# Loading the value weights beside the first x tiles of a transformer-layer kernel, and the order of its first stage

## What was changed

The value weights are issued once tile 0 of x has landed, and no longer once tile 4 has. The waits of SyncE on landed weights ahead of tiles 6, 7 and 9 are gone, and `ones` and `mask` are loaded behind tile 6. The identity has a semaphore of its own, which is all that TensorE's first transpose waits for. In `stage_a` two value parts of tile 0 stand ahead of the transpose of tile 2, and four more (of tiles 1, 2 and 0) ahead of that of tile 3. The rest of the list is also in another order.

```diff
 def stage_a(T, K, V, W, Q, N, S, A, X):
-
     S(0)
     S(1)
     A(0)
+    T(0)
+    A(1)
     S(2)
-    T(0)
+    T(1)
+    W(0, 0)
+    W(0, 1)
+    A(2)
     S(3)
-    A(1)
-    A(2)
-    T(1)
+    T(2)
+    W(1, 0)
+    W(1, 1)
+    W(2, 0)
     A(3)
+    W(0, 2)
+    T(3)
+    W(3, 0)
     S(4)
-    T(2)
-    T(3)
-    W(0, 0)
-    W(1, 0)
-    W(2, 0)
-    S(5)
-    W(3, 0)
-    S(6)
+    W(3, 1)
     A(4)
-    W(0, 1)
-    W(1, 1)
-    A(5)
     W(2, 1)
-    T(4)
-    W(3, 1)
-    W(0, 2)
-    W(1, 2)
-    W(2, 2)
     W(3, 2)
     V(0)
+    W(2, 2)
+    W(1, 2)
+    S(5)
+    S(6)
     V(1)
+    T(4)
     S(7)
     V(2)
+    A(5)
     V(3)
     V(4)
     T(5)
...
     Q(0)
-    V(12)
+    V(13)
     X(0)
+    X(1)
     Q(1)
-    V(13)
-    X(1)
+    N(0)
     V(14)
-    N(0)
+    N(1)
     V(15)
-    N(1)
...
@@ sync
         for i in range(4):
             y.dma_start(xst[0].ap()[:, i * 512:(i + 1) * 512],
                         dx[0:128, i * 512:(i + 1) * 512]).then_inc(x0_in[i], 16)
+            if i == 1:
+                y.dma_start(ident.ap(), dident).then_inc(ident_in, 16)
         x_load(1)
-        y.dma_start(ident.ap(), dident).then_inc(const_in, 16)
+        x_load(2)
+        x_load(3)
+        x_load(4)
+        x_load(5)
+        x_load(6)
         y.dma_start(ones.ap(), dones).then_inc(const_in, 16)
         y.dma_start(mask.ap(), dmask).then_inc(const_in, 16)
-        for t in range(2, 6):
-            x_load(t)
-        y.wait_ge(wv_in[3], 16)
-        x_load(6)
         x_load(7)
-        y.wait_ge(wk_in[0], 16)
...
         x_load(8)
-        y.wait_ge(wk_in[2], 16)
         x_load(9)
         x_load(10)
+        x_load(11)
+        x_load(12)
+        x_load(13)
...
@@ gpsimd
+        q.wait_ge(x0_in[3], 16)
+        q.dma_start(wv[0].ap(), dwv[0]).then_inc(wv_in[0], 16)
+        q.dma_start(wv[1].ap(), dwv[1]).then_inc(wv_in[1], 16)
+        q.dma_start(wv[2].ap(), dwv[2]).then_inc(wv_in[2], 16)
+        q.dma_start(wv[3].ap(), dwv[3]).then_inc(wv_in[3], 16)
         q.wait_ge(x_in[4], 16)
-        for i in range(4):
-            q.dma_start(wv[i].ap(), dwv[i]).then_inc(wv_in[i], 16)
-        for g in range(G):
-            if g == 2:
-                q.wait_ge(x_in[1], 32)
-            q.dma_start(wk[g].ap(), dwk[g]).then_inc(wk_in[g], 16)
+        q.dma_start(wk[0].ap(), dwk[0]).then_inc(wk_in[0], 16)
+        q.wait_ge(x_in[5], 16)
+        q.dma_start(wk[1].ap(), dwk[1]).then_inc(wk_in[1], 16)
+        q.wait_ge(x_in[1], 32)
+        q.dma_start(wk[2].ap(), dwk[2]).then_inc(wk_in[2], 16)
+        q.dma_start(wk[3].ap(), dwk[3]).then_inc(wk_in[3], 16)
@@ tensor
         def norms_k(i):
+            if i == 0:
+                e.wait_ge(const_in, 32)
...
-        e.wait_ge(const_in, 48)
+        e.wait_ge(ident_in, 16)
         stage_a(transpose_x, keys, values, ...)
```

More of the change, by code:

```diff
@@ L88, in stage_a @@
     T(7)
-    K(0, 2)
     S(9)
     A(8)
+    K(0, 2)
+    A(9)
+    S(10)
+    V(7)
+    T(8)
     K(0, 3)
-    S(10)
     S(11)
-    T(8)
     S(12)
-    A(9)
     K(1, 0)
+    A(10)
     S(13)
-    V(7)
+    S(14)
     T(9)
-    A(10)
+    A(11)
     V(8)
-    A(11)
     K(1, 1)
@@ L109, in stage_a @@
     K(1, 2)
+    T(11)
     A(13)
-    T(11)
-    S(14)
+    V(10)
+    T(12)
+    K(1, 3)
+    A(14)
+    T(13)
     S(15)
[L114 to L117, removed]
     K(2, 0)
@@ L120, in stage_a @@
     V(11)
-    T(13)
+    T(14)
+    V(12)
+    T(15)
     K(2, 1)
-    T(14)
     K(2, 2)
-    T(15)
     K(2, 3)
@@ L433, in bankb @@
         return psb[:, b * 1024:(b + 1) * 1024]
-    const_in, tab_in, tab2_in, tab3_in, sc_in, eps_done = sems(
-        nc, "const_in", "tab_in", "tab2_in", "tab3_in", "sc_in", "eps_done")
+    ident_in, const_in, tab_in, tab2_in, tab3_in, sc_in, eps_done = sems(
+        nc, "ident_in", "const_in", "tab_in", "tab2_in", "tab3_in", "sc_in", "eps_done")
     x0_in = sems(nc, *(f"x0_in{i}" for i in range(4)))
@@ L516, in sync @@
         x_load(8)
-        y.wait_ge(wk_in[2], 16)
         x_load(9)
         x_load(10)
+        x_load(11)
+        x_load(12)
+        x_load(13)
         y.dma_start(cosT[0].ap()[:, 512:1024], dcos[:, 512:1024]).then_inc(tab2_in, 16)
         y.dma_start(sinT[0].ap()[:, 512:1024], dsin[:, 512:1024]).then_inc(tab2_in, 16)
-        for t in range(11, 15):
-            x_load(t)
+        x_load(14)
         y.dma_start(cosT[1].ap(), dcos[:, 1024:2048]).then_inc(tab3_in, 16)
```

## The program it belongs to

```python
# x: (4, 2048, 2048) f32; T, M, D, G, H = 2048, 2048, 128, 4, 4
def _layernorm(x, axis=-1, eps=1e-5): ...
def attn(x, w_aq, w_ak, w_av, w_ao):
    q = einsum('bim,ghmd->bghid', x, w_aq)
    k = einsum('bim,gmd->bgid', x, w_ak)
    v = einsum('bim,gmd->bgid', x, w_av)
    q, k = rope(q), rope(k)
    s = einsum('bghid,bgjd->bghij', q * D**-0.25, k * D**-0.25)
    p = softmax(s - 1e30 * causal_mask)
    o = einsum('bghij,bgjd->bghid', p, v)
    return einsum('bghid,ghdm->bim', o, w_ao)
def ffn(x, wq_gate, s_gate, wq_up, s_up, wq_down, s_down):   # int32 weights, zero point 128
    return qlinear(silu(qlinear(x, wq_gate, s_gate)) * qlinear(x, wq_up, s_up), wq_down, s_down)

x = x + attn(_layernorm(x), ...)
x = x + ffn(_layernorm(x), ...)
```

## The kernel as it stood

| what | value |
|---|---|
| time, median of 3 runs | 1346.55 us (1346.25 to 1348.36) |
| the profiled execution: its time | 1348.53 us |
| its span on the slowest core (core 5) | 1347.0 us |
| spans of the 8 cores | 1340.4 to 1347.0 us |
| TensorE (PE) matmuls busy | 1307.3 us, 97% of the span |
| VectorE (DVE) busy | 989.4 us, 73% |
| ScalarE (ACT) busy | 691.9 us, 51% |
| moved by DMA | 145.31 MB, mean 108 GB/s |

### One profiled run, no edit

How to read it: one execution, slowest core, us unless ns; L and a number is a source line. 1 busy time by engine, 2 the same in 40 slices (tenths; PEclk the granted TensorE clock), 3 DMA queues, 4 the chain that set the end, 5 groups by cost and what they waited for, 6 DMA issues and landing times.

```text
span 1347.0 us, 22834 instructions; the slowest of 8 cores (1340.4 to 1347.0 us)
## 1 busy us (share of the span) xinstructions
PE 1307.3 (97%) x7360; PEld 648.5 (48%) x7360; DVE 989.4 (73%) x1649; ACT 691.9 (51%) x766; POOL 126.7 (9%) x212
## 2 busy tenths in 40 slices
PE   2999999999999999999999999999999999999996
PEld 2455466666664444444444444444444444444443
DVE  5478667777774456878778787787877859877886
ACT  5576177777774343555545545455544654243400
POOL 1000011211111000000000000000000200110000
PEclk9999999999999999999999999999999999999998
DMA  8972134333208632644455445544455896797625
GB/s 220 231 240 50 18 61 75 70 64 64 48 2 169 207 125 94 126 83 80 90 94 94 79 81 93 95 89 79 84 95 94 137 168 118 115 193 185 118 82 106
DMA packets 41587, 145.31 MB, mean 108 GB/s; under 512 B 5120, under 2 KB 5248, under 8 KB 37504
## 3 DMA queue, kind: packets, MB, share of 16 engines
q0 software_dynamic: 25344, 90.19, 38.5%
q1 hardware_dynamic: 16128, 53.66, 13.5%
HBM read 217.23 MB, written 16.78 MB: 174 GB/s over the span
## 4 chain that ended last, share of the span: by engine, by line
PE 95%; DMA 2%; DVE 1%; ACT 1%; issue 1%; SPq 0%; DVEq 0%; ACTq 0%; POOLq 0%
PE ps L916 39%; PE ps L1013 19%; PE ps L753 8%; PE ps L868 8%; PE ps L814 5%; PE ps L786 4%; PE ps L715 4%; PE ps L702 4%; DMA a_xst<-x_kv 1%; PE ps L678 1%; DMA a_wv<-w_v 1%; PE ps L768 1%; PE ps L883 1%; PE ps L825 0%; ACT a_PT L1116 0%
## 5 line engine op out<-in xcount | busy, mean ns | idle before, releaser
L916 PE MATMUL ps<-c_x2T,d_ws 128*128 128x512 bf16 x1376 | 311.2, 379 | 0.0
L916 PE MATMUL ps<-d_xs,d_ws 128*128 128x512 bf16 x1024 | 235.0, 379 | 0.0
L1127 ACT ACTIVATE d_ws<-d_ws,s_zpv 128x2048 bf16<-128x2048 bf16 x86 | 167.2, 1992 | 112.1 <-DMA d_ws<-w_gu 112.0
L916 PEld LDWEIGHTS ps<-c_x2T,d_ws 128*128 128x128 bf16 x1376 | 134.5, 98 | 161.9
L1116 ACT ACTIVATE a_PT<-ps,s_nbq 128x1024 bf16<-128x1024 f32 (+1 forms) x192 | 169.1, 902 | 45.9 <-PE ps L786 26.3
L1013 PE MATMUL ps<-e_wd,e_ga 128*128 128x512 bf16 x880 | 190.6, 379 | 0.0
L916 PEld LDWEIGHTS ps<-d_xs,d_ws 128*128 128x128 bf16 x1024 | 100.1, 98 | 120.7
L1439 DVE TENSOR_TENSOR d_ws<-d_ws 128x1024 bf16<-128x1024 bf16 x215 | 134.8, 684 | 19.1 <-ACT d_ws L1127 19.1
L1013 PEld LDWEIGHTS ps<-e_wd,e_ga 128*128 128x128 bf16 x880 | 86.2, 98 | 103.8
L753 PE MATMUL ps<-a_xlT,a_wq 128*128 128x512 bf16 x512 | 134.8, 379 | 0.6 <-DVE s_qmx L1327 0.5
L1192 ACT ACTIVATE e_wd<-e_wd,s_zpv 128x2048 bf16<-128x2048 bf16 (+1 forms) x48 | 87.2, 1861 | 65.7 <-DMA e_wd<-w_d 65.7
(11 more groups left out here) (112 smaller groups left out, 1497.4 us busy)
## 6 DMA issues: line engine op xcount, KB each, us to landing
d_ws<-w_gu POOLq DMA_DIRECT2D x86, 512.0 KB, 8.2
e_wd<-w_d POOLq DMA_DIRECT2D x40, 512.0 KB, 13.4
a_xst<-x_kv SPq DMA_DIRECT2D x15, 1024.0 KB, 10.3
a_wq<-w_q POOLq DMA_DIRECT2D x16, 512.0 KB, 6.6
a_wo<-w_o POOLq DMA_DIRECT2D x16, 512.0 KB, 8.5
c_xo<-x_kv SPq DMA_DIRECT2D x8, 1024.0 KB, 7.6
r_buf<-c_rt SPq DMA_DIRECT2D x8, 1024.0 KB, 5.0
e_rsl<-r_buf SPq DMA_DIRECT2D x32, 256.0 KB, 9.2
```

What stands on the lines that cost most here:

```text
L916: mm = e.matmul(bank(m_bank(q, k)), weights(q, w0 + c * 128, 128), moving[k](c), start=(c == 0), stop=(c == 7))
L1127: s.activation(half, half, AF.Identity, bias=zpv.ap()).then_inc(wz_done, 1)
```

## On the chip

The edit hardly moved the run time (+0.25%).

The changed kernel was 0.25% slower: the ratio of its times to those of the kernel before is 1.0025, with a 95% interval of 1.0014 to 1.0036 (median 1351.01 us of 10 runs, against 1347.32 of 10).

The account below looks back on a forecast made before the run. Loads were taken to bound the kernel up to 32 us, then TensorE. Six early value parts (5.2 us) minus 0 to 4 us of later fourth transpose gave about 3 us gain: 1343.6 us, range 1339.5 to 1347.5.

Parts of the forecast that it names:

- when the fourth transpose comes: First stage: tile 3 lands at 26 to 30 us, plus 6 us to transpose, so 32 to 36, 3 to 7 later.
- The shared transfers: First stage: early value weights share the engines with tiles 1 to 6; tile 3 lands at 26 to 30 us, not 21.
- The sum of 18 us: Loads from 12 us on: weights at 10.9 us plus what is left of tiles 1 to 3 at about 3 each.
- Worth of a part: First stage: each value part done before TensorE becomes dense gains 0.86 us; six of them make 5.2 us.
- the slow start: First matmuls: 28 took 7.89 us where 6.1 were due; expected to be paid once, as before.
- Nothing starves behind it: After the slow first matmuls: every tile brings TensorE more work than its load takes, so nothing should starve.
- The tail of the stage: End of the first stage: its new order was claimed to be worth some tenths of a microsecond.
- The rival: First stage: weights take two thirds of the engines, TensorE stands at transposes until 39 us, time 1349 us; slower, chance 0.13.

Follow-up runs that it names:

- the repeated comparison: The changed kernel, unedited, measured again on the same chip beside new runs of the kernel before: ratio 1.0011 (0.9999 to 1.0023), median 1349.22 us.
- either half alone: Kernel before with only the changed kernel's list stage_a: ratio 1.0038; changed kernel's loads and semaphores with the old list: ratio 1.0032.
- the first three experiments: Against the kernel before: new list alone 1.0038; new loads alone 1.0032; changed kernel with value parts moved behind the transposes 0.9997.
- the last three: Against the kernel before: changed kernel with tile 4 of x held 0.9976; kernel before with six extra matmuls 1.0003; changed kernel again 1.0011.

## Afterwards

### Why the prediction was wrong

Forecast was 1343.6 us, 3 us faster, from this sum: six value parts are done ahead of the fourth transpose (5.2 us of work), against a delay of 0 to 4 us of that transpose, counted from 32.13 us, where TensorE's dense stretch used to start. Measured were 1351.01 us.

- **The main cause of the measured loss.** The value weights, issued at 11.5 us instead of 24.3, share the transfers with tiles 1 to 6 of x, so the weights land 6.2 us apart instead of 3.3 (issue to landing 11.9 us for the first and 28.9 for the fourth, against 7.7 and 15.9). The new list of TensorE puts a part that needs the second weight ahead of the third transpose: it waits 4.06 us for it, and the whole pipeline of tiles waits behind. With tile 4 of x, and what SyncE issues behind it, held back until the second weight had landed, and nothing else changed, the wait fell to 1.22 us, the first key product moved from 53.05 to 50.6 us (medians of eight cores), and the kernel was 0.24% faster than before (0.9976, interval 0.9964 to 0.9988) instead of 0.25% slower.

- **The step that failed: when the fourth transpose comes.** I put it at 32 to 36 us, worked out from tile 3 of x landing at 26 to 30 us plus 6 us of statistics, normalising and transposing. Tile 3 landed earlier than that, at 24 us, and yet the fourth transpose came at 36.6 us on the median core (28.7 before): 7.9 us late, where 3 to 7 were forecast. The way from landing to transpose, put at 6 us, took 12.75 on core 5 (23.95 to 36.70). It was bound not by x but by the order: second weight (29.4), third transpose (31.07), its copy by ScalarE (32.22), the next normalising (34.25), fourth transpose (36.70). I reckoned when each load ends, but not which engine stands waiting in front of it, nor what waits behind that engine. Not tested is ScalarE's own part in it: the next tile's statistics were ready at 27.04 us, but its normalising stood in the list behind the copying out of the third tile. With the value parts that need the second and third weights moved behind the transposes that they had held up, and no other change to the list, the fourth came at 32.2 us, and the kernel took as long as before (0.9997, interval 0.9983 to 1.0010).

- **A term of the sum was left out.** The fourth transpose was set against the old start of the dense stretch, but dense work starts only when the transpose has been made and copied out: 2.0 us later on core 5 (36.70 to 38.70). The stretch began 6.6 us later than before (38.70 against 32.13), and not 0 to 4. With the fourth transpose at 36 us, still within the range forecast, the sum should have read 5.2 us less 5.9.

- **The shared transfers were foreseen, their order of landing not.** The weights' price, "2.7 us each after the first", was read from the times between issue and landing, but they were issued 0.6 us apart: they landed 3.3 us apart. The sum of 18 us put tile 3 at 26 to 30 us and it landed at 24, because weights and tiles take equal turns and so not all four weights were ahead of it. Instead tiles 4 and 5 pushed the third and fourth weights to 35.5 and 42.1 us (the third worked out: the median of the four latencies is 20.0 us and the second's 17.2, so the third's is 22.8, from its issue at 12.66). With the parts moved out of the way of the transposes, TensorE stood 2.62 us for the fourth.

- **Worth of a part, and the slow start.** A part at the dense rate is 0.86 us, as forecast, and six of them were done early. The slow first matmuls were said to be paid once, as before. They were paid in the gaps: two parts took 1.86 us each, and the dense stretch began at full rate (32 matmuls in 7.09 us, against 28 in 7.89 before). On core 5 the sum is then: dense 6.6 us later (38.70 against 32.13), less 5.2 for the parts, less 1.85 for the slow start (7.89 - 28 x 0.216), is -0.5; with some 0.7 us more of small gaps until the first key product that is 0.2 later, and 53.1 against 52.9 us was measured. On the other cores the kernel before had been dense sooner (31.2 us on the median core), which makes about 1 us of the 1.35 us of the median.

- **Nothing starves behind it.** This held: TensorE is dense from 53 us on, and both kernels need 113.3 us from the first key product to the first score product.

- **The tail of the stage.** The old kernel's wait of 0.5 us on VectorE, at a query product just behind the first stage in its trace, is gone with the new order, as "some tenths" had it. It is too little to turn the sum.

- **The rival.** The other side was named as TensorE standing at the third and fourth transposes, because tiles 2 and 3 of x come late, with 1349 us. The place was right and its reason wrong: tile 2 had landed by 18.25 us, against 17.70 before, and what TensorE stood at was the second weight.

- **The rest of the loss.** The first stage explains 1.35 us of some 3.5 (1.2 where two executions of each are taken). Over the timed runs, the changed kernel's fastest core was 1.4 us and the median core 1.7 us above those of before, but the slowest 3.7 (against 16 runs of before that were not made beside them, so this is a weak comparison). Measured again the slowest core was only 0.9 us above before, the median core 1.1. With 1.3 us of extra matmuls put into the kernel before, the slowest core lost 0.9 us and the whole 0.03% (-0.09% to 0.16%), so a late stage is not magnified. On the slowest core of the first profile, the extra sits at the first down-projection weights; the windows of the changed kernel, core 5 (stretch, length, busy us of PE, PEld, DVE, ACT, POOL, granted clock, DMA share, GB/s):

```profile
1100.00:1120.00 20.00, 20.00 (x94) 9.07 (x93) 10.96 (x13) 10.88 (x9) 1.06 (x2) 1.00 0.56 84
1120.00:1140.00 20.00, 18.07 (x84) 7.89 (x82) 19.32 (x25) 10.92 (x9) 2.11 (x4) 1.00 0.98 181
```

TensorE stands 1.93 us in the second window. The kernel before has such a wait too, on three of its eight cores and up to 1.6 us, and which cores have it differs between kernels. With tile 4 of x held back, where the kernel was faster than before, four cores have it, up to 1.9 us. That it varies from run to run, and is not of the change, is what this and the repeated comparison suggest; it is not shown.

### What to carry to other kernels

Starting a load earlier makes every load in flight beside it later, so work out the landing times of both queues together, and hold back what is needed last. Then go through each engine's list in order: an item that waits for a late landing holds everything behind it, also on the engines that follow, so a step that feeds a pipeline (here the transpose) belongs ahead of any optional work whose operand isn't there yet. An order and the loads that it was made for are one change: here either half alone made the first key product later (by 6.9 and 3.3 us) than both together (1.35 us).

### What the runs showed of the hardware

- Loads issued by SyncE (f32 tiles) and by GpSimd (f32 to bf16) that were in flight together advanced at equal rates: some 6 us for each megabyte in f32 of either, against 3.3 us with one kind alone (in the kernel before, tile 2 reached its statistics at 17.7 us and tile 4 had landed by 24.3, two tiles in 6.6 us, and the value weights landed 3.3 us apart). With tile 4 held, the second weight came 3.1 us after the first.
- In the first 35 us matmuls behind idle time ran at half rate: four matmuls of 512 columns took 1.86 us, issued 0.43 us apart, which is the 1.2 GHz level, against 0.216 us in dense stretches, the 2.4 GHz level. The granted clock reads 1.00 in these windows all the same, so here the level is read from the spacing. The Trainium skill, "TensorE: Matmul & The Clock Gate", section "What's actually happening", has it that the throttled state is the default and activity lifts it. This trace agrees: the part behind 4.06 us of standing ran at the lower level.
- Later in the stage the granted clock does show a fall. With the value parts moved behind the transposes TensorE stood 2.62 us at 39.7; the clock read 1.00 until 43.5 us, 1.2 us after work had resumed, and 0.51 from there to 46.5. So 8 matmuls and 16 transposes took 4.3 us instead of 2.8, and the stand cost 1.5 us on top of itself. The clock fell so on four of the eight cores, which had stood 2.5 to 2.6 us; on the four others, which had stood 2.0 to 2.5, the clock stayed at 1.00.
- The kernel before drifted by itself: its median was 1346.74 us beside the first three experiments and 1348.42 beside the last three on the same chip, a drift of 1.7 us, half the size of the effect measured here. Only comparisons with runs made side by side mean anything at this scale.
